# Smaller clears, a first half's search moved into waits, two casts moved back, and a scratch gather ahead of the real ones

## The chip, the core and the metric

The kernel runs on one core of one Trainium2 chip. The metric is the device time of one execution in microseconds, the median of the runs shown.

## The reference

A layer of gated cross attention is followed by a gated mixture of experts. x has 4 x 256 = 1024 tokens of 128 features; the context has 4 x 64 rows of 64 features; all is float32.

```python
# attention: 16 heads of 8, keys and values from the context
x = x + tanh(g_xattn) * ((softmax(q @ k.T * 8 ** -0.5) @ v) @ Wo.T)   # q from layernorm(x) @ Wq.T
# experts: E = 8, the two best per token
z = layernorm(x)
logits = z @ switch_w.T + switch_b
topw, sel = top_k(logits, 2); topw = softmax(topw)
out_e = (silu(z @ gate_w[e].T) * (z @ up_w[e].T)) @ down_w[e].T       # F = 352
x = x + tanh(g_ffn) * sum over the two chosen e of topw * out_e
```

## The kernel before, in words

Each engine (TensorE, VectorE, ScalarE, GpSimd, SyncE) has its own instruction list, written out by hand in the order in which it runs; semaphores join them. An instruction that waits holds up all that stands behind it on its engine.

**Opening.** SyncE loads x in three pieces (units of 2, 2 and 4 tiles of 128 tokens), then the weights of the experts in four pairs into w_raw. VectorE clears tiles first (L514 to L525: v_blk, ones_blk, h, xg, the unloaded corner of w_raw, then small ones) and only then takes the statistics of unit 0 (`ln1_moments`, L532 to L544). GpSimd raises the variance to -1/2 (`ln_rstd`, L324), VectorE normalises (`normalise`, L549). GpSimd also builds the block forms of keys and values: `key_block` (L328), `value_block` (L335); its list runs ln_rstd(0), key_block(0), ln_rstd(1), ln_rstd(2), then the rest of the key and value blocks, then four iotas and a mask.

**Attention.** For each of eight tiles TensorE makes scores, VectorE takes the maximum per head and subtracts it (`shift`, L568 and L570), ScalarE takes the exponential (L417), TensorE transposes, ScalarE copies the transpose (`probsT_copy`, L426). For each of four batches TensorE forms weighted values (L911) and VectorE divides by the sums (`heads`, L576 and L578). Into the same list of ScalarE are set eight casts of expert weights to float32r (`hi_weights`, L433), one per step; after each GpSimd subtracts to get the low part (`lo_weights`, L340).

**Routing.** The tokens form two halves of four tiles. For each half: projection and `residual` (L583), second statistics and moments (L532 to L544), GpSimd's `ln2_rstd` (L367), TensorE's transpose of x1 and the router's matmuls (`x1T_`, L941, `route`, L954), VectorE's `ln2_shift` (L595), `router` (L609 to L616), `top_two` (the two best: maxima L622, their difference L625, indices L627) and `counts` (L634 to L644). ScalarE stores normalised rows (`ln2`, L463) and takes tanh of the difference. Then TensorE's `ranks` count tokens across partitions, and VectorE's `lanes`, `block_ends`, `blocks_of_pairs` and `experts_of_blocks` (L649 to L706) work out, for 23 blocks of 128 token-expert pairs, which row lies where and which expert each block has. `pair_rows` (L710) turns this into row numbers, on which GpSimd waits; `pair_shares` (L716 to L726) makes the weights of the pairs. TensorE reads the 23 experts into registers and multiplies to keep busy (`keep_warm`, L948) at three places.

**Experts.** For each block GpSimd gathers its 128 rows by an indirect DMA (L375); TensorE transposes them, multiplies by gate and up, transposes h, multiplies by down; ScalarE and VectorE convert and combine; VectorE sums into y (`y_sum`, L808); GpSimd scatters y to DRAM by an indirect DMA (L379). There are eight gather slots and eight scatter slots. GpSimd's list is: eight gathers, then gather(b + 8) and scatter(b - 2) in turn, then the scatters that are left. Behind the last scatter the pairs are loaded again and added to x1, and the output is stored.

## Time and profile before

| | |
|---|---|
| median of 3 runs (lowest to highest) | 144.92 us (144.72 to 145.41) |
| the profiled execution | 143.87 us, of which its span is 142.0 us |
| busy share of the span | TensorE 76%, VectorE 73%, GpSimd 55%, ScalarE 44% |
| mean granted clock of TensorE | 0.867 of full speed |
| chain of work that ended last | TensorE 49%, VectorE 24%, ScalarE 10%, issue 8%, DMA 4%, GpSimd 2% |

The span runs from the first instruction to the last. In the rows further down all times are microseconds from the span's start unless they are marked ns; an instruction's row gives its start, its length, its engine, the source line, the operation, output and input tiles and how many were merged. A bracket at the end gives the idle time of the engine ahead of it and who ended it ("issue": nothing that the profile shows). PE is TensorE, PEld its weight loads, DVE is VectorE, ACT ScalarE, POOL GpSimd, SP SyncE; a q behind it is the engine's sequencer or queue. Clear of those, the busy share of the page by 40 slices of 3.55 us shows how the engines take turns:

```profile
PE   5648999798976635969329799999999999982000
DVE  6886679999969967689970477887788788762053
POOL 4063960868686922000047777777777877787000
PEclk9975589999999995556986999999999999999555
```

Each digit is a tenth of the slice; the last line is the granted clock of TensorE, where 5 is its lower level, 1.2 GHz, and 9 stands for nine tenths of its upper level, 2.4 GHz, or more.

### The profile page before, as it was taken

To read this page: it belongs to the slowest core of one execution; us is meant where nothing else is said; L and a number is where in the kernel's file an instruction comes from. 1 tells how busy PE (TensorE), PEld (TensorE's weight loads), DVE (VectorE), ACT (ScalarE), POOL (GpSimd) and SP (SyncE) were. 2 spreads that over 40 slices of the span, in tenths; PEclk is the share of its full clock that TensorE was granted. 3 is DMA by queue.
4 is the path that set the end of the run, shared out by engine and by line. 5 is a ranking of instruction groups with operands and counts; after the bars stand their busy time and mean duration, and the time that the engine had idled before them with its cause. 6 is when DMAs were issued, how large, how long until landed. Compare 5 with 4: busy or idle time off the path is not lost.

```text
span 142.0 us, 2461 instructions
## 1 busy us (share of the span) xinstructions
PE 107.3 (76%) x753; PEld 86.1 (61%) x753; DVE 104.0 (73%) x294; ACT 62.5 (44%) x127; POOL 78.6 (55%) x90
## 2 busy tenths in 40 slices
PE   5648999798976635969329799999999999982000
PEld 5434426364755423847227789999999999972000
DVE  6886679999969967689970477887788788762053
ACT  3112249988979603520000455565655556440000
POOL 4063960868686922000047777777777877787000
PEclk9975589999999995556986999999999999999555
DMA  4899950000000000450001222121221122111293
GB/s 108 162 297 356 332 189 0 5 0 0 0 0 7 0 0 0 143 152 3 0 9 53 55 55 55 51 46 39 59 43 37 46 48 42 37 41 32 60 273 111
DMA packets 10878, 10.46 MB, mean 74 GB/s; under 512 B 1902, under 2 KB 9203, under 8 KB 10866
## 3 DMA queue, kind: packets, MB, share of 16 engines
q1 hardware_dynamic: 8146, 7.09, 16.9%
q0 software_dynamic: 1472, 2.56, 7.6%
q10 hardware_dynamic: 1248, 0.66, 1.7%
q8 instruction: 7, 0.11, 0.4%
q14 instruction: 5, 0.04, 0.1%
HBM read 7.68 MB, written 3.08 MB: 76 GB/s over the span
## 4 chain that ended last, share of the span: by engine, by line
PE 49%; DVE 24%; ACT 10%; issue 8%; DMA 4%; POOL 2%; ACTq 1%; POOLq 0%; DVEq 0%
PE banks L1055 5%; PE banks L1046 5%; PE banks L1048 5%; PE banks L1067 5%; PE banks L1047 5%; ACT probsT L426 4%; PE banks L911 4%; PE banks L1069 4%; DMA y_pairs<-y_rows 3%; PE banks L879 3%; PE banks L948 3%; DVE rden L576 2%; ACT w L433 2%; PE banks L1031 2%; DVE in_lane L667 2%
## 5 line engine op out<-in xcount | busy, mean ns | idle before, releaser
L375 POOL DMA_INDIRECT xg<-x_rows,rows x23 | 22.3, 970 | 22.4 <-DVE rows L710 15.7
L379 POOL DMA_INDIRECT y_rows<-y,rows x23 | 23.0, 1000 | 7.0 <-issue 5.8
L340 POOL TENSOR_TENSOR w<-w_raw,w 128x1088 fp32r<-128x1088 f32 x8 | 20.0, 2506 | 9.3 <-ACT w L433 9.3
L796 DVE SCALAR_TENSOR_TENSOR h<-silu,share,banks 128x352 f32<-128x352 f32 x23 | 13.3, 579 | 6.1 <-ACT silu L485 6.1
L1046 PE MATMUL banks<-w,xg_hi 128*128 x46 | 16.8, 364 | 0.8 <-DVE xg_lo L791 0.8
L801 DVE TENSOR_TENSOR h_lo<-banks,h_hi 128x384 fp32r<-128x384 f32 x23 | 12.8, 557 | 5.3 <-ACT h_hi L489 5.3
L481 ACT CAST xg_hi<-banks 128x128 fp32r<-128x128 f32 x23 | 6.0, 267 | 22.7 <-PE banks L1031 22.5
L948 PE MATMUL banks<-w 128*128 128x512 f32 x34 | 13.2, 560 | 2.6 <-issue 2.6
L489 ACT CAST h_hi<-banks 128x384 fp32r<-128x384 f32 x23 | 11.1, 481 | 9.2 <-PE banks L1055 9.2
L1048 PE MATMUL banks<-w,xg_lo 128*128 x46 | 15.0, 325 | 0.0
L1047 PE MATMUL banks<-w,xg_hi 128*128 x46 | 14.8, 323 | 0.0
L1067 PE MATMUL banks<-w,h_hi 128*128 x69 | 14.0, 311 | 0.6 <-DVE y L808 0.6
L485 ACT ACTIVATE silu<-banks 128x352 f32<-128x352 f32 x23 | 10.7, 466 | 6.3 <-PE banks L1048 6.3
L948 PEld LDWEIGHTS banks<-w 128*128 128x128 f32 x34 | 9.5, 290 | 4.9 <-issue 2.7
L1055 PE MATMUL banks<-ident,h 128*128 128x128 f32 x69 | 11.4, 274 | 0.6 <-DVE h_lo L801 0.5
L568 DVE TENSOR_REDUCE row_max<-banks 128x16 f32<-128x1024 f32 x8 | 9.7, 1216 | 2.5 <-PE banks L879 2.4
L879 PE MATMUL banks<-k_blk,qT 64*128 64x512 f32 x32 | 10.9, 765 | 0.5 <-ACT qT L412 0.5
L1067 PEld LDWEIGHTS banks<-w,h_hi 128*128 128x128 f32 x69 | 9.8, 190 | 1.0 <-issue 0.8
L808 DVE TENSOR_REDUCE y<-banks 128x128 f32<-128x256 f32 x23 | 9.5, 414 | 1.1 <-PE banks L1069 1.1
L1069 PE MATMUL banks<-w,h_lo 128*128 x69 | 10.2, 257 | 0.0
L570 DVE TENSOR_TENSOR probs<-banks,row_max 128x1024 f32<-128x1024 f32 x8 | 9.8, 1224 | 0.3
L1046 PEld LDWEIGHTS banks<-w,xg_hi 128*128 128x128 f32 x46 | 9.1, 199 | 1.0 <-issue 1.0
(149 smaller groups left out, 222.0 us busy)
## 6 DMA issues: line engine op xcount, KB each, us to landing
w_raw<-experts_w SPq DMA_DIRECT2D x4, 960.0 KB, 8.9
x_rows<-xn SPq DMA_DIRECT2D x4, 256.0 KB, 2.6
y_pairs<-y_rows SPq DMA_DIRECT2D x4, 128.0 KB, 3.2
y_pairs<-y_rows ACTq DMA_DIRECT2D x4, 128.0 KB, 3.7
out<-x SPq DMA_DIRECT2D x4, 128.0 KB, 1.8
w_raw<-experts_tail SPq DMA_DIRECT2D x4, 96.0 KB, 8.8
xg<-x_rows,rows POOLq DMA_INDIRECT x23, 2.7
y_rows<-y,rows POOLq DMA_INDIRECT x23, 2.3
```

Source lines behind the costliest of these rows:

```text
L340: pool.tensor_tensor(w[:, e, 1], w_raw[:, e, 1], f32(w[:, e, 0]), ALU.subtract).then_inc(w_lo_ready, 1)
L375: pool.indirect_dma_start(xg[:, b % GATHERED], None, x2_rows, bass.IndirectOffsetOnAxis(rows[:, b:b + 1], 0)).then_inc(gathered[b % GATHER ...
L379: pool.indirect_dma_start(y_rows, bass.IndirectOffsetOnAxis(rows[:, b:b + 1], 0), y[:, b % SCATTERED], None, bounds_check=PAIRS_ALL - 1, o ...
L796: dve.scalar_tensor_tensor(h[:, b % 2, 0:FF], silu[:, b % 2], share[:, b:b + 1], banks[:, GU_BANK + 2 * (b % 2) + 1, 0:FF], ALU.mult, ALU. ...
L879: mm = pe.matmul(banks[:, SCORES + HALVES * (j % 2) + s], qT[rows, j * P:(j + 1) * P], k_blk[rows, b].rearrange("p h k -> p (h k)"), start ...
L948: pe.matmul(banks[:, WARM_BANK], w[:, 0, 0, 0:P], w[:, 0, 0, 0:512], start=True, stop=True)
L1046: pe.matmul(dst, xg_hi[:, b % 2], weights(b, 0, m * FF, FF), start=True, stop=False)
L1047: pe.matmul(dst, xg_hi[:, b % 2], weights(b, 1, m * FF, FF), start=False, stop=False)
L1048: pe.matmul(dst, xg_lo[:, b % 2], weights(b, 0, m * FF, FF), start=False, stop=True).then_inc(done, 1)
L1055: mm = pe.transpose(banks[:, HT_BANK, c * BLOCK:(c + 1) * BLOCK], h[:, b % 2, c * P:(c + 1) * P], ident[:])
L1067: pe.matmul(both, h_hi[:, b % 2, c], pair, start=(c == 0), stop=False)
L1069: mm = pe.matmul(both[:, 1], h_lo[:, b % 2, c], weights(b, 0, 2 * FF + c * D, D), start=False, stop=(c == KC - 1))
```

## The change

VectorE's clears of h and xg cover only what is needed, and the clear of w_raw is GpSimd's. Of `top_two` the two parts are named `highest` and `indices`; the first half's router, highest, indices and counts stand earlier in VectorE's list. The last two weight casts stand behind the first x1T copy on ScalarE, and their low parts, each in two pieces, behind ln2_rstd(0) on GpSimd. GpSimd makes lanes_b and below_b. experts_i is made after the row numbers. shares_by_lane stands ahead of the third group of warm matmuls, ranks(0) ahead of the first, and two groups are shorter. Ahead of GpSimd's wait for the row numbers stands one indirect gather of 128 times row 0 of the switch weights into a tile that nothing reads.

```diff
-WARM = (8, 16, 10)
+WARM = (6, 16, 4)
...
+        first_row = sb("first_row", [P, 1], U32)
+        sw_copies = sb("sw_copies", [P, E])
...
+            pool.wait_ge(mask_ready, 2)
+            pool.memset(w_raw[TAIL:P, :, 1, HEAD:ROW], 0.0).then_inc(w_pads_cleared, 1)
+            pool.wait_ge(w_pads_cleared, 1)
...
-            def lo_weights(e):
+            def lo_weights(e, parts=1):
                 pool.wait_ge(w_hi_ready, e + 1)
-                pool.tensor_tensor(w[:, e, 1], w_raw[:, e, 1], f32(w[:, e, 0]), ALU.subtract).then_inc(w_lo_ready, 1)
+                for n in range(parts):
+                    some = slice(n * ROW // parts, (n + 1) * ROW // parts)
+                    ins = pool.tensor_tensor(w[:, e, 1, some], w_raw[:, e, 1, some], f32(w[:, e, 0, some]), ALU.subtract)
+                ins.then_inc(w_lo_ready, 1)
...
-            for e in range(E):
+            pool.wait_ge(iotas_ready, 1)
+            pool.tensor_copy(lanes_b[:], iota_s[:]).then_inc(lanes_ready, 1)
+            pool.wait_ge(below_set, 1)
+            pool.tensor_copy(below_b[:], below[:]).then_inc(below_ready, 1)
+            for e in range(E - 2):
                 lo_weights(e)
...
-            for g in range(NG):
-                ln2_rstd(g)
+            ln2_rstd(0)
+            for e in range(E - 2, E):
+                lo_weights(e, 2)
+            ln2_rstd(1)
...
+            pool.memset(first_row[:], 0).then_inc(first_row_ready, 1)
+            pool.wait_ge(first_row_ready, 1)
+            pool.indirect_dma_start(sw_copies[:], None, switchT, bass.IndirectOffsetOnAxis(first_row[:], 0)).then_inc(sw_copies_gathered, 16)
+            pool.wait_ge(sw_copies_gathered, 16)
             pool.wait_ge(pads_cleared, 1)
             pool.wait_ge(x2_stored, 64)
...
-                if 1 <= j <= E:
+                if 1 <= j <= E - 2:
                     hi_weights(j - 1)
...
+            x1T_copy(0)
+            for e in range(E - 2, E):
+                hi_weights(e)
             act.activation(table_scrap[:], tanh_g[:], ACT.Silu)
-            x1T_copy(0)
-            x1T_copy(1)
             ln2(0)
             tanh_of_gap(0)
+            x1T_copy(1)
             ln2(1)
             tanh_of_gap(1)
...
-            dve.memset(h[:], 0.0)
-            dve.memset(xg[:], 0.0)
-            dve.memset(w_raw[TAIL:P, :, 1, HEAD:ROW], 0.0)
+            dve.memset(h[:, :, FF:FP], 0.0)
+            dve.memset(xg[0:1, 0], 0.0)
...
             ln2_moments(0)
-            dve.wait_ge(iotas_ready, 4)
-            dve.tensor_copy(lanes_b[:], iota_s[:]).then_inc(lanes_ready, 1)
-            dve.wait_ge(below_set, 1)
-            dve.tensor_copy(below_b[:], below[:]).then_inc(below_ready, 1)
             dve.wait_ge(sums_done, 1)
             dve.tensor_copy(sw_sum[:], banks[:, SW_SUM_BANK, 0:E]).then_inc(sums_copied, 1)
             dve.wait_ge(sums_copied, 1)
             logits_mean(0)
             heads(NB - 1)
+            ln2_shift(0)
+            router(0)
+            highest(0)
             residual(1)
             ln2_statistics(1)
             ln2_moments(1)
-            ln2_shift(0)
-            router(0)
             logits_mean(1)
+            indices(0)
+            counts(0)
             ln2_shift(1)
             router(1)
-            top_two(0)
-            counts(0)
-            top_two(1)
+            highest(1)
+            indices(1)
             counts(1)
...
             pair_rows()
+            experts_as_integers()
             pair_shares()
...
+            ranks(0)
             keep_warm(WARM[0])
-            ranks(0)
             ranks(1)
...
+            shares_by_lane()
             keep_warm(WARM[2])
-            shares_by_lane()
```

## Rows read from the trace of the kernel before

**Rows 1.** Timeline, GpSimd, 71 to 132: start, length, instruction, [idle before, releaser].
```profile
72.62 1.21 POOL L375 DMA_INDIRECT xg<-x_rows,rows  x1 [15.72 <-DVE rows L710]
74.14 0.95 POOL L375 DMA_INDIRECT xg<-x_rows,rows  x1 [0.30 <-issue]
...
130.67 0.98 POOL L379 DMA_INDIRECT y_rows<-y,rows  x1 [0.31 <-issue]
```

**Rows 2.** Waits, GpSimd, 71 to 132: us in total, times, longest.
```profile
POOL y_rows L379 <- issue: 5.8, 19, 0.3
```

**Rows 3.** Timeline, VectorE, 71 to 131.
```profile
71.55 0.16 DVE L710 TENSOR_SCALAR rows<-banks 128x23 uint32<-128x23 f32 x1
...
84.83 0.41 DVE L808 TENSOR_REDUCE y<-banks 128x128 f32<-128x256 f32 x1
...
129.41 0.42 DVE L808 TENSOR_REDUCE y<-banks 128x128 f32<-128x256 f32 x1 [1.09 <-PE banks L1069]
```

**Rows 4.** Timeline, all engines, 0 to 24.
```profile
4.41 0.91 DVE L518 MEMSET w_raw<- 32x1024 f32 x1 [0.25 <-issue]
...
5.88 0.42 DVE L532 BATCH_NORM_STATS2 stats<-x 128x6 f32<-128x128 f32 x2
...
7.66 1.04 POOL L328 TENSOR_TENSOR k_blk<-kT,half_mask 128x512 f32<-128x512 f32 x1
7.71 1.33 DVE L549 TENSOR_SCALAR xn<-x,mv,rstd 128x128 f32<-128x128 f32 x2 [0.67 <-POOL rstd L324]
...
12.46 1.11 DVE L549 TENSOR_SCALAR xn<-x,mv,rstd 128x128 f32<-128x128 f32 x4 [0.65 <-POOL rstd L324]
...
13.87 0.60 POOL L335 TENSOR_TENSOR v_blk<-v_in,pair_mask 128x64 f32<-128x64 f32 x2 [1.45 <-ACT v_in L438]
...
18.91 1.22 DVE L568 TENSOR_REDUCE row_max<-banks 128x16 f32<-128x1024 f32 x1 [1.00 <-PE banks L879]
```

**Rows 5.** DMA issues, 0 to 12: count, KB each, median us to landing.
```profile
x<-x SPq DMA_DIRECT2D x2, 128.0 KB, 2.6
```

**Rows 6.** Timeline, all engines, 40 to 72.
```profile
43.42 1.11 ACT L433 CAST w<-w_raw 128x1088 fp32r<-128x1088 f32 x1
...
44.61 4.99 POOL L340 TENSOR_TENSOR w<-w_raw,w 128x1088 fp32r<-128x1088 f32 x2 [1.26 <-ACT w L433]
...
45.34 1.80 DVE L544 TENSOR_SCALAR var_eps<-mv 128x4 f32<-128x4 f32 x1
...
46.52 1.07 PE L911 MATMUL banks<-probsT,ones_blk 128*32 128x256 f32 x16
...
47.19 2.50 DVE L761 CAST below_b<-below 128x128 bf16<-128x128 f32 x1
...
49.56 1.00 POOL L367 TENSOR_TENSOR rstd<-var_eps,minus_half 128x4 f32<-128x4 f32 x1
...
49.80 0.19 DVE L601 TENSOR_TENSOR mean_part<-mv,sw_sum 128x32 f32<-128x32 f32 x1
49.91 1.75 DVE L576 RECIPROCAL rden<-banks 128x256 f32<-128x256 f32 x1
...
53.53 0.75 DVE L583 SCALAR_TENSOR_TENSOR x<-banks,tanh_g,x 128x512 f32<-128x512 f32 x1 [1.42 <-PE banks L924]
...
58.10 0.19 DVE L609 TENSOR_TENSOR centred<-banks,mean_part 128x32 f32<-128x32 f32 x1 [1.01 <-PE banks L954]
...
58.66 0.36 DVE L622 MAX8 top<-logits 128x8 f32<-128x8 f32 x4
...
60.74 0.36 DVE L622 MAX8 top<-logits 128x8 f32<-128x8 f32 x4
...
62.82 0.20 DVE L649 TENSOR_TENSOR rank_e<-upto,banks 128x32 f32<-128x32 f32 x1
```

**Rows 7.** Windows, 8 to 9: engines in the page's order, then PEclk, DMA, GB/s.
```profile
8.00:9.00 1.00, 0.00 (x0) 0.00 (x0) 1.00 (x3) 0.00 (x0) 0.70 (x1) 0.83 0.93 346
```

**Rows 8.** Page, costliest groups: busy us, mean ns, idle before.
```profile
L948 PE MATMUL banks<-w 128*128 128x512 f32 x34 | 13.2, 560 | 2.6 <-issue 2.6
```

More of the change, by code:

```diff
@@ L203, in build @@
         zeroed, ident_ready, mask_ready = sem("zeroed"), sem("ident_ready"), sem("mask_ready")
-        iotas_ready, below_set, lanes_ready, below_ready, pads_cleared = sem("iotas_ready"), sem("below_set"), sem("lanes_ready"), sem("below_ready"), sem("pads_cleared")
+        iotas_ready, below_set, lanes_ready, below_ready = sem("iotas_ready"), sem("below_set"), sem("lanes_ready"), sem("below_ready")
+        pads_cleared, w_pads_cleared = sem("pads_cleared"), sem("w_pads_cleared")
         exponent_ready, consts_ready = sem("exponent_ready"), sem("consts_ready")
@@ L218, in build @@
         stats2_ready, mv2_ready, var2_ready, rstd2_ready = sem("stats2_ready"), sem("mv2_ready"), sem("var2_ready"), sem("rstd2_ready")
-        no_row_stored = sem("no_row_stored")
+        no_row_stored, first_row_ready, sw_copies_gathered = sem("no_row_stored"), sem("first_row_ready"), sem("sw_copies_gathered")
         x2_ready, x1T_done, x1T_copied, x2_stored = sem("x2_ready"), sem("x1T_done"), sem("x1T_copied"), sem("x2_stored")
@@ L429, in hi_weights @@
             def hi_weights(e):
-                act.wait_ge(pads_cleared, 1)
+                act.wait_ge(w_pads_cleared, 1)
                 act.wait_ge(w_loaded[e // PER_LOAD], 16)
@@ L617, in router, with highest @@
                                   swb[:].unsqueeze(1).to_broadcast([P, GT, E]), ALU.add).then_inc(logits_ready, 1)
-            def top_two(g):
+            def highest(g):
                 dve.wait_ge(logits_ready, g + 1)
@@ L625, in top_two, with indices @@
                 dve.tensor_tensor(gap[:, of_group(g)], top[:, of_group(g), 0], top[:, of_group(g), 1], ALU.subtract).then_inc(gap_ready, 1)
+            def indices(g):
                 for t in range(g * GT, (g + 1) * GT):
@@ L704, in experts_of_blocks, with experts_as_integers @@
                 dve.tensor_reduce(experts_f[:], passed[:], AX.X, ALU.add).then_inc(experts_f_ready, 1)
+            def experts_as_integers():
                 dve.wait_ge(experts_f_ready, 1)
```

## The prediction

> **What bounds the kernel now.** The chain of waits on the page gives TensorE 49%, and the share of busy time gives it 76%, so one would look at TensorE first. The timeline of GpSimd says something else. From 72.62 us to the start of the last scatter at 130.67 us GpSimd issues 23 gathers and 23 scatters [rows 1], and the waits of that stretch show no more than 0.3 us ahead of any of them, mostly under "issue" [rows 2]; the few under other names are 0.3 as well. So it issues without a pause, about 59 us for 46 instructions, and TensorE's loop lies inside that. VectorE has the last y ready at 129.41 + 0.42 = 129.83, 0.84 us ahead of the last scatter [rows 1, 3]. The end of the kernel therefore follows the moment when the row numbers are ready (71.55 + 0.16 = 71.71, [rows 3]) plus the GpSimd queue plus a tail of 142.0 - 131.65 = 10.35 us, which the change does not touch. Whatever TensorE gains after the row numbers is worth nothing. So I ask of each edit only whether `rows` comes earlier, and whether the queue of 46 begins sooner after it. The stages ahead of that, in order: an opening in which VectorE's clears hold its first statistics back (5.88, [rows 4]), an attention loop from 18.91 in which ScalarE and VectorE run without gaps, and a routing stretch on VectorE.
>
> **Opening.** The clears of h and xg shrink and the clear of w_raw goes to GpSimd, which has only masks to make before VectorE's first variance. I price its memset at the 0.91 us of VectorE's [rows 4]; it lies beside the load of x and the statistics, and would cost only what it took beyond some 2 us. VectorE is then free at about 3.3, and x has landed at 0.79 + 2.6 = 3.4 (issue time of the first load plus [rows 5]). So the statistics start at 3.45 instead of 5.88, and xn, 1.83 later as before, at 5.28. Before, the first two xn instructions took 1.33 (7.71 to 9.04) because GpSimd's k_blk (7.66 to 8.70) ran beside them; four later ones with GpSimd idle took 1.11, 0.28 each [rows 4]. k_blk waits for a copy that ends after 5.28, so xn now escapes it and ends at 5.85, 3.2 us earlier.
>
> What does that collide with? The moments of the second unit now lie beside k_blk, whose end their var_eps has to await: I charge half of 1.04, 0.5. From the first xn pair to the last four xn 12.46 - 9.04 = 3.42 passed; now they start at 5.85 + 3.42 + 0.5 = 9.8. Before, GpSimd was idle then, since v_blk came only at 13.87. Now the values are copied earlier too, and both start on the same reciprocal deviation. The four xn share the time with v_blk (0.30 each) and k_blk (1.04). If they alternate, the four wait for 0.3 + 0.3 + 1.04 + 0.3 = 1.9 and end at 9.8 + 1.1 + 1.9 = 12.8. The first two shifts follow: one row_max and one probs, 2.5 with the small instruction ahead, so the second row_max, which opens the gapless loop, stands at 15.5 instead of 18.91. With rounding for TensorE between, **3.3 us** gained. Bounds: with no collision the four end at 10.9 and the gain is 5.3. If GpSimd runs its whole row of four v_blk pairs and three k_blk first (4 x 0.6 + 3 x 1.04 = 5.5), they end at 16.4 and the gain is nothing. I take the alternation, because var_eps at 45.34 got its turn exactly at the seam between two GpSimd instructions (44.61 + 2.5 = 47.1, [rows 6]). TensorE's clock fell from full to half speed in the 9th microsecond, in which TensorE did nothing [rows 7]; that idle time is gone, but another one may follow while TensorE waits for the last xn. With the half clock there, the second scores end at about 15.8: 0.3 less gain, inside the range.
>
> **Attention loop.** Nothing in it is shortened until its end, so it shifts as a whole. The two last casts (1.1 each, [rows 6]) leave ScalarE's queue. The one at 43.42 stood ahead of the last probsT copies, so the last weighted values end at 47.59 - 0.9 = 46.7.
>
> **From there to the routing.** Before, the reciprocal after them started at 49.91, because var_eps (1.80) and below_b (2.50) waited for GpSimd's casts of 2.5 each [rows 6]. Both casts of constants go to GpSimd's idle time, and at var_eps GpSimd is now idle. Reciprocal at 46.8: 3.1 earlier. Between 58.66 and 60.74 stood search and counts of the first half, 2.08, in the serial end; they go into waits. The router (0.56, from 58.10 to 58.66), the four maxima (0.36) and two small instructions (0.2 each, like mean_part) go ahead of residual(1), which waited 1.42 for TensorE; the rest of the 2.08, 1.5, goes where VectorE waited 1.01 and where the router's 0.56 has just left [rows 6]. So lanes, before at 62.82, could come 3.1 + 2.08 = 5.2 earlier.
>
> But the delayed casts now run on GpSimd from about 46.7 for 5.0 us (four pieces of 1.25), just where shift, router and gap of the first half stand. No row shows an instruction with two SBUF operands beside such a cast. Bounds: mean_part took a normal 0.19 beside GpSimd's rstd (49.56 to 50.56), then nothing is lost; var_eps, as small, with all operands in SBUF and beside the very cast in question, waited for its end, then these instructions get one turn per piece, and the maximum is found only when the last piece ends: 46.7 + 5.0 and 0.3 for VectorE's own turns is 52.0, and with logits, maxima and gap (0.75) residual(1) starts at 52.8. Without the blocking it starts as long after the reciprocal as before, 53.53 - 49.91 = 3.6, at 50.4. So 2.4 to 2.5 lost. Nearest is var_eps, the same GpSimd instruction. So **2.7 us** gained, 5.2 at best.
>
> The Trainium skill (SBUF, section "Who interferes with whom") says that a VectorE instruction with two SBUF inputs contends with a GpSimd instruction that reads SBUF, and the one issued second waits for the whole of the first. By that rule the sum is the one with 2.7, but the trace disagrees with its letter at mean_part, which by the rule would have waited until 50.56 and did not [rows 6]; by that row alone the gain would be 5.2.
>
> **Row numbers first.** experts_i goes behind rows: 0.09 earlier; I take **0.1**.
>
> **Scratch gather.** The first gather started 72.62 - 71.71 = 0.91 after its row numbers and took 1.21; the second 0.30 and 0.95 [rows 1]. Extra: 0.87. If a first use is what costs, the scratch gather (done while GpSimd waits idle for 15.7 us, so it hides) takes it away; if VectorE's casts beside it cost, nothing goes. I take **0.5**, bounds 0 and 0.87. A rule bears on it: the Trainium skill (SBUF, section "SBUF: two separate sides") has GpSimd unable to write descriptors while VectorE runs a two-port instruction. By it the 0.87 would stay, since those VectorE instructions stay, and the sum would be 6.1; no row tells the two apart.
>
> **Warm matmuls and shares order.** Eight matmuls of 13.2 / 34 = 0.39 us of busy time [rows 8] less and shares first: TensorE starts its loop over 1 us sooner against the row numbers. GpSimd's queue hides all of it: worth nothing.
>
> **Sum.** 3.3 + 2.7 + 0.1 + 0.5 = 6.6. The profiled execution: 143.87 - 6.6 = 137.3, span 135.4. The timed median is 1.05 above the profiled execution, so 144.92 - 6.6 = 138.3.
>
> **Rivals.**
> A, small VectorE instructions pass beside the casts (mean_part speaks for it, var_eps against): 3.3 + 5.2 + 0.6 = 9.1, 135.8.
> B, no collision at the last four xn, because the values come late or VectorE wins the port each time: 5.3 + 2.7 + 0.6 = 8.6, 136.3. A and B together 133.7.
> C, GpSimd wins it each time and the opening gains nothing: 141.6. Against it stands the seam at 47.1.
> D, slower: the loop starts at half clock because only four warm matmuls stand ahead, and TensorE, not GpSimd, ends last. A block costs 2.03 at full clock ((129.41 - 84.83) / 22, [rows 3]) and about twice that at half. TensorE has 0.84 of room, 1 more from its earlier start, and the 6.6 gained: it decides from four cold blocks on; with ten it would be 2.03 x 10 - 8.4 = 12 slower, 157. Against it: TensorE is busy nearly all of the loop, and the loop's slices of the page show full clock.
> That the scratch gather warms nothing is in the forecast's range: 138.8.
>
> **Chances.** Forecast 0.45 (137.5 to 139.3), A 0.22, B 0.18 (both together counted there), C 0.08, D 0.04, others 0.03. The range reaches over A and B and half-way to C: 134.2 to 140.6. About 0.5% (0.7 us) is what a measurement can tell: all but D, a far worse C and unknowns are faster.
>
> **What will show it.** First statistics near 3.45; the last four xn stretched beside v_blk and k_blk; var_eps(0) at 0.17; shift, scaled and logits of the first half one per cast piece, or not stretched (A); first gather 0.3 to 0.5 after rows and 0.95 long; GpSimd without gaps to the last scatter. A gap ahead of a scatter that waits for y would prove the bound wrong, and with it the claim that TensorE's gain is worth nothing.

## The result: 5.8% faster; the sum came out, several of its terms did not

The changed kernel takes 136.88 us (median of four runs, 136.05 to 137.5) against 145.16 for the kernel before in the same comparison; the ratio is 0.9423, 95% interval 0.9354 to 0.9492. The forecast was 138.3, with a range of 134.2 to 140.6. The profiled execution went from 143.87 to 137.5 us, its span from 142.0 to 135.7: 6.3 less in the span where 6.6 stood in the sum. The medians lie further apart (8.3) because the profiled execution of before is faster than each of the four runs compared here and that of after is the slowest of its own. One thing that differs between executions of one kernel, TensorE's clock, is shown below. In clears_only, lo7_after_gap and after_again single slower runs are left out of the ratio (the medians are over all runs), and the profiles of the last two are of such a run, so only single steps are read from them.

The page of the changed kernel, GpSimd's busy share and TensorE's granted clock by 40 slices of 3.39 us:

```profile
POOL 7276937777776916000577868778777787786000
PEclk9999999999999965589655899999999999999655
```

GpSimd's idle stretch ahead of its gathers is shorter (11.96 instead of 15.72, with the scratch gather ahead of it), and the clock line dips around the routing as before. In the opening it no longer dips, which misleads, as the next view shows.

Timeline of the opening, all engines (start, length, instruction, idle before and releaser), for [rows 4]:

```profile
3.27 0.49 DVE L552 BATCH_NORM_STATS2 stats<-x 128x6 f32<-128x128 f32 x2 [0.24 <-DMA x<-x]
...
5.18 0.60 DVE L569 TENSOR_SCALAR xn<-x,mv,rstd 128x128 f32<-128x128 f32 x2 [0.69 <-POOL rstd L330]
...
5.28 1.22 PE L864 MATMUL banks<-ctxT_sb,wkv 64*128 64x256 f32 x2
...
7.05 1.05 POOL L334 TENSOR_TENSOR k_blk<-kT,half_mask 128x512 f32<-128x512 f32 x1 [1.91 <-ACT kT L421]
7.05 1.97 PE L871 MATMUL banks<-wkv,ctxT_sb 64*64 64x128 f32 x16
...
9.77 1.11 DVE L569 TENSOR_SCALAR xn<-x,mv,rstd 128x128 f32<-128x128 f32 x4 [0.38 <-POOL rstd L330]
...
15.29 1.22 DVE L588 TENSOR_REDUCE row_max<-banks 128x16 f32<-128x1024 f32 x1
```

Statistics start at 3.27 instead of 5.88, the first two xn take 0.60 for both instead of 1.33, since k_blk now starts only after them, and the second row_max stands at 15.29 instead of 18.91: 3.62 gained. The two matmuls of the keys take 1.22 here; in before, with the granted clock at its upper level there, they took 0.69. The sixteen matmuls of the values take 1.97 here, and as long in before, where the granted clock between 9 and 12 us was 0.50:

```profile
9.71 1.97 PE L848 MATMUL banks<-wkv,ctxT_sb 64*64 64x128 f32 x16
```

In other profiles of the same opening code (unsplit, below) they take 1.09. So TensorE runs at half speed in this opening although the clock line says full.

Timeline of routing, VectorE and GpSimd, for [rows 6]:

```profile
41.71 0.17 DVE L564 TENSOR_SCALAR var_eps<-mv 128x4 f32<-128x4 f32 x1
...
42.94 5.21 POOL L348 TENSOR_TENSOR w<-w_raw,w 128x544 fp32r<-128x544 f32 x4
43.02 1.76 DVE L596 RECIPROCAL rden<-banks 128x256 f32<-128x256 f32 x1 [0.82 <-PE banks L934]
...
45.15 0.44 DVE L615 SCALAR_TENSOR_TENSOR mean_rstd<-mv,rstd 128x4 f32<-128x4 f32 x1
...
45.72 1.20 DVE L633 TENSOR_TENSOR scaled<-centred,rstd 128x32 f32<-128x32 f32 x1
46.95 1.25 DVE L636 TENSOR_TENSOR logits<-scaled,swb 128x32 f32<-128x32 f32 x1
...
48.74 0.75 DVE L603 SCALAR_TENSOR_TENSOR x<-banks,tanh_g,x 128x512 f32<-128x512 f32 x1
...
56.07 0.20 DVE L671 TENSOR_TENSOR rank_e<-upto,banks 128x32 f32<-128x32 f32 x1
...
64.67 0.18 DVE L734 TENSOR_SCALAR rows<-banks 128x23 uint32<-128x23 f32 x1
```

var_eps passes in 0.17 (1.80 before). The reciprocal starts at 43.02, 27.7 after the second row_max, where it was 31.0 before. Then mean_rstd, scaled and logits take 0.44, 1.20 and 1.25 instead of 0.15 to 0.19: each ends where one of GpSimd's four cast pieces ends (the subtractions for the low parts, 42.94 to 48.15, 1.3 each). residual(1) starts 5.72 after the reciprocal, before it was 3.62. Lanes start at 56.07.

Timeline of GpSimd from the row numbers on, for [rows 1]:

```profile
65.65 0.95 POOL L390 DMA_INDIRECT xg<-x_rows,rows  x1 [11.96 <-DVE rows L734]
66.90 1.21 POOL L390 DMA_INDIRECT xg<-x_rows,rows  x1 [0.30 <-issue]
68.42 0.94 POOL L390 DMA_INDIRECT xg<-x_rows,rows  x1 [0.30 <-issue]
...
79.85 1.02 POOL L394 DMA_INDIRECT y_rows<-y,rows  x1 [0.49 <-issue]
...
124.15 0.98 POOL L394 DMA_INDIRECT y_rows<-y,rows  x1 [0.54 <-issue]
```

The first and the last y of VectorE, for [rows 3]:

```profile
78.62 0.41 DVE L831 TENSOR_REDUCE y<-banks 128x128 f32<-128x256 f32 x1
...
122.95 0.42 DVE L831 TENSOR_REDUCE y<-banks 128x128 f32<-128x256 f32 x1 [1.09 <-PE banks L1092]
```

The row numbers are ready at 64.67 + 0.18 = 64.85 instead of 71.71. The first gather now takes 0.95, but the second 1.21. The first scatter has 0.49 ahead of it and the last 0.54, where 0.30 is usual.

Read in three stretches, the profiles of all kernels but shares_late (a single run, below) give this table. A is the start of the second row_max (the opening), B the time from there to the start of lanes (attention and routing), D the time from the row numbers' end to the start of the last scatter (expert loop). Between lanes and the row numbers' end lie 8.8 to 8.9 in all.

| kernel | A | B | D | median us | ratio to before (95%) |
|---|---|---|---|---|---|
| before | 18.91 | 43.91 | 58.96 | 145.16 | |
| after | 15.29 | 40.78 | 59.30 | 136.88 | 0.9423 (0.9354 to 0.9492) |
| clears_only | 15.15 | 44.65 | 60.14 | 141.74 | 0.9721 (0.9632 to 0.981) |
| no_scratch | 15.31 | 40.78 | 59.39 | 137.58 | 0.9501 (0.9441 to 0.9562) |
| lo7_after_gap | 15.11 | 38.81 | 59.22 | 133.61 | 0.9214 (0.9141 to 0.9286) |
| casts_in_loop | 15.39 | 42.14 | 58.87 | 138.08 | 0.9493 (0.9416 to 0.9571) |
| warm_old | 13.59 | 40.78 | 59.62 | 136.28 | 0.9397 (0.9304 to 0.949) |
| search_late | 15.26 | 39.44 | 59.62 | 135.47 | 0.9308 (0.9209 to 0.9406) |
| lo7_xn_warm | 13.02 | 39.09 | 58.88 | 133.14 | 0.9174 (0.9097 to 0.9251) |
| after_again | 14.99 | 41.98 | 59.35 | 136.95 | 0.9458 (0.9371 to 0.9546) |
| xn_wait | 13.04 | 40.77 | 59.57 | 135.32 | 0.9374 (0.9313 to 0.9436) |
| unsplit | 14.03 | 40.71 | 59.57 | 137.53 | 0.9533 (0.9473 to 0.9593) |
| lo7_xn_warm_up20 | 13.07 | 38.60 | 58.87 | 133.87 | 0.9274 (0.9217 to 0.9331) |

The times of one kernel spread by 0.6 to 2.6 us. A spreads from 13.59 to 15.39 among the kernels with the opening code of after, and D from 58.87 to 59.62 among those with its expert loop and warm groups. B is steadier: 40.71 to 40.78 in after and the four kernels of the table whose edit does not touch that stretch or leaves it as long, though 41.98 in after_again. So a step is judged by its own column and not by the median, where the two differ, and a difference in A or D inside those spreads is not put down to an edit.

### The profile page after: what moved, and what is told of

The parts are those of the page before. It is cut to its first block, busy times and chain, and to the rows that moved or that the text cites. A ratio compares the mean times of both kernels' runs of the same rounds, so it can differ in the third digit from the quotient of the medians.

```text
span 135.7 us, 2449 instructions
## 1 busy us (share of the span) xinstructions
PE 105.6 (78%) x745; PEld 85.3 (63%) x745; DVE 99.6 (73%) x291; ACT 62.7 (46%) x127; POOL 81.5 (60%) x97
## 4 chain that ended last, share of the span: by engine, by line
PE 50%; DVE 16%; ACT 11%; DMA 8%; issue 7%; POOL 4%; ACTq 1%; POOLq 0%; DVEq 0%
ACT probsT L445 6%; PE banks L934 6%; PE banks L1069 5%; PE banks L1071 5%; PE banks L1070 5%; PE banks L1078 5%; PE banks L1090 5%; PE banks L1092 4%; DMA y_pairs<-y_rows 3%; POOL y_rows L394 3%; DMA xg<-x_rows,rows 3%; PE banks L860 3%; PE banks L902 2%; PE banks L1054 2%; ACT w L452 2%
## 5 line engine op out<-in xcount | busy, mean ns | idle before, releaser
L348 POOL TENSOR_TENSOR w<-w_raw,w 128x1088 fp32r<-128x1088 f32 (+1 forms) x10 | 20.2, 2038 | 6.6 <-ACT w L452 6.6
L1069 PE MATMUL banks<-w,xg_hi 128*128 x46 | 17.6, 383 | 0.1
L1071 PE MATMUL banks<-w,xg_lo 128*128 x46 | 15.5, 337 | 0.0
L1070 PE MATMUL banks<-w,xg_hi 128*128 x46 | 15.4, 336 | 0.0
L902 PE MATMUL banks<-k_blk,qT 64*128 64x512 f32 x32 | 10.0, 703 | 0.5 <-ACT qT L431 0.5
L1069 PEld LDWEIGHTS banks<-w,xg_hi 128*128 128x128 f32 x46 | 9.7, 211 | 0.4 <-issue 0.4
L1078 PEld LDWEIGHTS banks<-ident,h 128*128 128x128 f32 x69 | 9.0, 143 | 1.4 <-DVE h_lo L824 1.0
L971 PE MATMUL banks<-w 128*128 128x512 f32 x26 | 9.8, 539 | 0.0
```

Source lines behind the costliest of these rows:

```text
L348: ins = pool.tensor_tensor(w[:, e, 1, some], w_raw[:, e, 1, some], f32(w[:, e, 0, some]), ALU.subtract)
L902: mm = pe.matmul(banks[:, SCORES + HALVES * (j % 2) + s], qT[rows, j * P:(j + 1) * P], k_blk[rows, b].rearrange("p h k -> p (h k)"), start ...
L1069: pe.matmul(dst, xg_hi[:, b % 2], weights(b, 0, m * FF, FF), start=True, stop=False)
L1070: pe.matmul(dst, xg_hi[:, b % 2], weights(b, 1, m * FF, FF), start=False, stop=False)
L1071: pe.matmul(dst, xg_lo[:, b % 2], weights(b, 0, m * FF, FF), start=False, stop=True).then_inc(done, 1)
L1078: mm = pe.transpose(banks[:, HT_BANK, c * BLOCK:(c + 1) * BLOCK], h[:, b % 2, c * P:(c + 1) * P], ident[:])
```

## The experiments

**clears_only: the clears alone, on the kernel before.**

```diff
-            dve.memset(h[:], 0.0)
-            dve.memset(xg[:], 0.0)
-            dve.memset(w_raw[TAIL:P, :, 1, HEAD:ROW], 0.0)
+            dve.memset(h[:, :, FF:FP], 0.0)
+            dve.memset(xg[0:1, 0], 0.0)
...
+            pool.memset(w_raw[TAIL:P, :, 1, HEAD:ROW], 0.0).then_inc(w_pads_cleared, 1)
```

> The kernel before with the clears alone changed. Theory: the 3.6 us by which the second row_max came earlier (18.91 before, 15.29 after) are all the clears', and the attention loop only hands them on. So the second row_max near 15.3, the row numbers near 68.1 and a time near 141.4 (ratio 0.975). Rival: the attention loop or the casts eat part of it, then row numbers at 69 or later and 142.5 or more.

141.74 us. The opening's gain is the clears' (A 15.15), the row numbers come at 68.68, and the time is as expected. But the way is another one than in the changed kernel's profile. Timeline of VectorE:

```profile
6.48 0.99 DVE L546 TENSOR_SCALAR var_eps<-mv 128x2 f32<-128x2 f32 x1
...
10.02 1.89 DVE L551 TENSOR_SCALAR xn<-x,mv,rstd 128x128 f32<-128x128 f32 x4 [0.65 <-POOL rstd L327]
...
15.15 1.23 DVE L570 TENSOR_REDUCE row_max<-banks 128x16 f32<-128x1024 f32 x1 [0.78 <-PE banks L881]
```

Here TensorE's clock was up at the keys (0.70), so the values came early, and the collision that the prediction described is there: var_eps waits for k_blk (0.99 instead of 0.17), and the last four xn take 1.89 instead of 1.11. TensorE then idles for 2.09, its granted clock falls to 0.50 in the 12th microsecond, and the second row_max comes hardly sooner than with half speed all along. B is 0.74 longer than before, so part of the gain is lost: the reciprocal starts 31.0 after the second row_max as before, but residual(1) follows 4.37 later instead of 3.62. These 0.75 are the projection's, whose eight matmuls took 2.08 in all against 1.32 before, as TensorE ran at half speed. D is 1.18 longer too: TensorE began its loop 8.98 after the row numbers (7.77 before), with the granted clock at 0.50 through the warm matmuls ahead of it, and the last scatter waited for the last y.

**after_again: the changed kernel once more.** No edit.

> The changed kernel itself, once more, for a second profile beside the other three. Theory 'the clock's rise differs from run to run': the same code shows a second row_max anywhere from 13.6 (clock up from the keys on, last four xn 1.9 long) through 15.1 to 15.3 (half clock, xn 1.1 long), and times from 135 to 137.5. Rival: the kernels differ in their opening, and this one shows 15.3 with xn of 1.1 again.

136.95 us (135.94 to 137.99). Keys 0.67, the last four xn 1.89, second row_max 14.99: the same code opens in two ways, so the opening differs by execution and not by kernel. A third way is in warm_old and unsplit, with xn of 1.90 and a clock that is up from the values on: second row_max at 13.59 and 14.03. In unsplit the keys still take 1.22 and the values only 1.09. The expected 13.6 to 15.3 held to 0.1 for these kernels. This profile of after_again has a loss that was not expected and that no other shows: its third row_max comes at 19.07, 4.08 after the second (2.4 to 2.6 elsewhere), with the granted clock at 0.50 from 12 to 18 us, and B is 1.2 longer.

**xn_wait: value blocks behind the last xn.**

```diff
             pool.wait_ge(v_copied, 1)
+            pool.wait_ge(xn_ready, 3)
```

> The changed kernel with value blocks behind the last xn and nothing else. Theory: the last four xn take 1.1 whatever the clock; with an early clock the second row_max then stands near 13.0 (13.6 to 15.1 without the wait), at half clock at 15.3. Time 134.8 to 136.9, by the clock. Rival: the later value blocks hold up the first weighted values, and the row numbers come later than the second row_max says.

The ratio is 0.9374 beside 0.9458 for after_again on the same chip; the intervals overlap. Timeline of VectorE:

```profile
9.56 1.11 DVE L570 TENSOR_SCALAR xn<-x,mv,rstd 128x128 f32<-128x128 f32 x4 [0.38 <-POOL rstd L330]
...
13.04 1.21 DVE L589 TENSOR_REDUCE row_max<-banks 128x16 f32<-128x1024 f32 x1
```

With the clock up and no collision the second row_max stands at 13.04, and B is 40.77, so the later value blocks hold nothing up. The opening can thus lose 2 us in two ways: at full clock GpSimd's value blocks stand in the way of xn, at half clock TensorE is late itself. The wait takes away the first; no profile shows it at half clock. All four runs lie within 0.8 us.

**casts_in_loop: the last two casts and their low parts back where they were.**

```diff
-            for e in range(E - 2):
+            for e in range(E):
                 lo_weights(e)
...
             ln2_rstd(0)
-            for e in range(E - 2, E):
-                lo_weights(e, 2)
             ln2_rstd(1)
...
-                if 1 <= j <= E - 2:
+                if 1 <= j <= E:
                     hi_weights(j - 1)
...
             x1T_copy(0)
-            for e in range(E - 2, E):
-                hi_weights(e)
```

> The changed kernel with the last two casts and their low parts back in the loop, as before. Theory: moving them gained 0.9 us at the last weighted values and lost 2.1 us to the port, so taking the move back costs little or gains: var_eps(0) waits for a cast, the reciprocal starts near 44.0 instead of 43.0, but scaled and logits take 0.19 each and residual(1) starts near 48.4 instead of 48.74; time 136.5 to 137.0. Rival: the move is worth the 3 us of the earlier reciprocal, then 138.5 or more.

138.08 us; B is 42.14, 1.36 longer. The theory missed, and the rival's 138.5 is not reached either. Timeline of VectorE:

```profile
41.80 1.80 DVE L560 TENSOR_SCALAR var_eps<-mv 128x4 f32<-128x4 f32 x1
...
43.71 2.36 DVE L617 TENSOR_TENSOR mean_part<-mv,sw_sum 128x32 f32<-128x32 f32 x1
45.99 1.74 DVE L592 RECIPROCAL rden<-banks 128x256 f32<-128x256 f32 x1
```

var_eps waits for one cast, as before; then mean_part, with two operands in SBUF, takes 2.36 and ends with the next cast, and the reciprocal, which needs neither, stands behind it in VectorE's list until 45.99. I had let it start at 44.0, because I counted var_eps alone. So moving the casts is worth 1.4 us, even though their new place costs 2.1.

Behind the row numbers this profile differs from after's, with the same warm groups and the same loop code. Timeline of TensorE:

```profile
73.15 0.32 PE L1066 MATMUL banks<-w,xg_hi 128*128 x1
```

In the first block the matmuls of gate and up take 0.32 here and 0.49 in after. The granted clock is back at its upper level when the block starts, the first y comes 12.34 after the row numbers (14.18 in after), the last scatter has its usual 0.30 ahead of it, and D is 58.87.

**lo7_after_gap: the last expert's low part waits for the first half's gap.**

```diff
-            for e in range(E - 2, E):
-                lo_weights(e, 2)
+            lo_weights(E - 2, 2)
+            pool.wait_ge(gap_ready, 1)
+            lo_weights(E - 1, 2)
```

> The changed kernel, but GpSimd's low part of the last expert waits until VectorE has the first half's gap. Theory 'one turn per piece': scaled and logits were held to the ends of two pieces of the last expert (1.20 and 1.25 us long); now they take 0.19 each, the gap comes about 46.9 instead of 48.8, and residual(1) starts near 47.0. Then the last expert's pieces lie beside residual and statistics, which read at most one SBUF operand, and only var_eps(1) waits for their end, near 49.6 instead of 50.84. Lanes 1.1 to 1.3 earlier, time 135.7. Rival: the 1.2 us are not the port's but something else of these instructions, then they stay and nothing is gained, 136.9.

133.61 us. Timeline, VectorE in routing:

```profile
45.55 0.19 DVE L634 TENSOR_TENSOR scaled<-centred,rstd 128x32 f32<-128x32 f32 x1
45.78 0.19 DVE L637 TENSOR_TENSOR logits<-scaled,swb 128x32 f32<-128x32 f32 x1
...
46.58 0.75 DVE L604 SCALAR_TENSOR_TENSOR x<-banks,tanh_g,x 128x512 f32<-128x512 f32 x1
...
48.68 0.62 DVE L565 TENSOR_SCALAR var_eps<-mv 128x4 f32<-128x4 f32 x1
```

scaled and logits take 0.19 each with GpSimd idle beside them (as they do in lo7_xn_warm with the same edit), residual(1) starts 3.74 after the reciprocal, and var_eps(1) alone waits, 0.45. B falls by 1.97, as much as this 1.98: TensorE still does the second half's x1 transposes and router matmuls at half speed (1.12 and 1.85, as in after). The expected 1.1 to 1.3 had let var_eps(1) end near 49.6 and all behind it shift with it; it ended at 49.30, and its 0.45 then lay in the 0.54 that VectorE waits in after for the second half's router matmuls. So the 2.1 us were GpSimd's casts, and one wait in GpSimd's list removes nearly all of it.

**unsplit: the last two low parts in one piece each.**

```diff
-                lo_weights(e, 2)
+                lo_weights(e)
```

> The changed kernel with the last two low parts in one piece each (2.5 us) instead of two of 1.25. Theory 'one turn per piece': mean_rstd waits for the first piece's end near 45.5, scaled for the second's near 48.1 (2.3 us long), logits then takes 0.19, and residual(1) stands at 48.5 to 48.8 as now. So the split is worth nothing, 136.9. Rival: VectorE needs three turns of 2.5, residual(1) at 50 or later, 138 or more.

B is 40.71, the same as with the split. Timeline of VectorE:

```profile
44.31 2.34 DVE L633 TENSOR_TENSOR scaled<-centred,rstd 128x32 f32<-128x32 f32 x1
46.68 0.19 DVE L636 TENSOR_TENSOR logits<-scaled,swb 128x32 f32<-128x32 f32 x1
...
47.41 0.75 DVE L603 SCALAR_TENSOR_TENSOR x<-banks,tanh_g,x 128x512 f32<-128x512 f32 x1
```

One turn per piece: scaled waits 2.34 for the whole last piece and logits none. residual(1) starts 5.66 after the reciprocal (5.72 with the split). The ratio of 0.9533 beside 0.9458 for after_again does not resolve it, as the intervals overlap.

**search_late: the first half's router, search and counts back in the serial end.**

```diff
+            x1T_copy(1)
             ln2(0)
             tanh_of_gap(0)
-            x1T_copy(1)
...
             heads(NB - 1)
-            ln2_shift(0)
-            router(0)
-            highest(0)
             residual(1)
             ln2_statistics(1)
             ln2_moments(1)
+            ln2_shift(0)
+            router(0)
             logits_mean(1)
+            ln2_shift(1)
+            router(1)
+            highest(0)
             indices(0)
             counts(0)
-            ln2_shift(1)
-            router(1)
             highest(1)
```

The edit also puts ScalarE's second x1T copy back ahead of ln2(0), as before.

> The changed kernel with the first half's router, maxima, indices and counts back behind the second half's router, as before, and the casts left where the change puts them. Theory 'the two moves cancel': the search then is 2.1 us longer in the serial end, but residual(1) no longer stands behind shift, scaled and logits, which the casts' pieces hold up for 2.1, and starts near 46.6 instead of 48.74. Lanes near 56.0 as now, time 136.9 (within 0.4). Rival: the search in waits is a gain of its own of about 2 us, then 138.9.

135.47 us, B 39.44, 1.34 shorter than with the search in the waits. Timeline of VectorE:

```profile
46.45 0.75 DVE L603 SCALAR_TENSOR_TENSOR x<-banks,tanh_g,x 128x512 f32<-128x512 f32 x1 [1.25 <-PE banks L947]
...
54.70 0.20 DVE L671 TENSOR_TENSOR rank_e<-upto,banks 128x32 f32<-128x32 f32 x1
```

The two moves do more than cancel, so the theory missed, the other way than its rival. The search in the serial end costs its 2.1, but residual(1) starts 3.47 after the reciprocal instead of 5.72, and TensorE is still at full speed for the second half's x1 transposes (0.66 busy, 1.12 in after) and router matmuls (1.03, 1.85 in after). By B of this one profile, this part of the change, with the casts where they stand, is a loss of 1.3 us; the ratio (0.9308 beside 0.9423) does not resolve it. lo7_after_gap keeps it and takes the casts out of its way, and is 0.6 shorter still.

**no_scratch: without the scratch gather.**

```diff
-            pool.indirect_dma_start(sw_copies[:], None, switchT, bass.IndirectOffsetOnAxis(first_row[:], 0)).then_inc(sw_copies_gathered, 16)
-            pool.wait_ge(sw_copies_gathered, 16)
```

> The changed kernel without the scratch gather. Theory 'VectorE beside it': a gather takes 1.21 instead of 0.95 when VectorE's pair_shares lie beside it, whether or not a gather ran before. Then the scratch gather is worth about 0.1, time 137.0, the third gather starts 3.6 to 3.7 us after the row numbers. Rival 'first use': the first gather starts 0.9 after the row numbers and takes 1.21, and the second gather still takes 1.21 as it does with the scratch gather, so the third starts at 3.9 and the time is 137.3 or more.

D is 59.39 instead of 59.30. Timeline of GpSimd:

```profile
65.78 1.22 POOL L390 DMA_INDIRECT xg<-x_rows,rows  x1 [13.65 <-DVE rows L730]
67.31 0.95 POOL L390 DMA_INDIRECT xg<-x_rows,rows  x1 [0.30 <-issue]
```

The first gather starts 0.92 after the row numbers (0.80 with the scratch gather) and takes 1.22, the second takes 0.95; the third starts 3.70 after them instead of 3.57. The scratch gather is worth 0.13 at the third gather, near the 0.1 of the theory, and its first gather takes the 1.22 of the rival; the next run tells the two apart. The 0.7 us between the medians lies inside what the intervals leave open.

**shares_late: VectorE idle beside the first three gathers.**

```diff
             experts_as_integers()
+            dve.wait_ge(gathered[2], 16)
             pair_shares()
```

> The changed kernel, but VectorE's pair_shares wait until the third gather has landed, so that VectorE is idle beside the first three gathers; TensorE's loop starts some 5 us later, so the total time is not the point. Theory 'VectorE beside it': the second gather takes 0.95 instead of 1.21. Rival 'order of use': the second takes 1.21 again, with VectorE idle. Both: the first starts 0.78 to 0.80 after the row numbers, as every indirect DMA that waits for VectorE; if VectorE's small casts were what delays it, it starts at 0.5 or less.

142.25 us in a single run, and the loop's later start makes the time no measure of it. Timeline of GpSimd, with VectorE's shares_of:

```profile
51.11 1.22 POOL L399 DMA_INDIRECT sw_copies<-switchT,first_row  x1 [0.30 <-POOL first_row L397]
64.31 0.95 POOL L390 DMA_INDIRECT xg<-x_rows,rows  x1 [11.97 <-DVE rows L734]
65.56 0.94 POOL L390 DMA_INDIRECT xg<-x_rows,rows  x1 [0.30 <-issue]
...
70.49 1.31 DVE L750 TENSOR_TENSOR shares_of<-in_block,w_parts 128x1104 f16<-128x1104 f16 x1
70.55 2.06 POOL L390 DMA_INDIRECT xg<-x_rows,rows  x1 [0.30 <-issue]
```

With VectorE idle the second gather takes 0.94. So its 1.21 in the changed kernel is VectorE's, and shares_of (1.31 long) is what runs there. The moved shares_of shows how: the gather that now starts just behind its start takes 2.06 and ends at 72.61, 0.81 after shares_of (71.80). In after shares_of runs from 65.99 to 67.30, the second gather starts at 66.90 and ends at 68.11, again 0.81 after it, and so it is, within 0.01, in the second gather of the ten profiles with a scratch gather and shares_of in its usual place. Such a gather is held up until shares_of ends. One that starts first is not: in no_scratch the first gather starts 0.24 ahead of shares_of and ends 0.33 ahead of its end.

The first gather starts 0.81 after the row numbers: the small casts do not delay it. And the scratch gather itself takes 1.22 or 1.23 in all eleven profiles that have one, with shares_of nowhere near it: the first indirect DMA of a kernel is 0.27 longer. The scratch gather thus saves 0.27 of a first use and 0.12 of the start, and in the changed kernel the 0.27 comes back, because the second gather now starts inside shares_of, 0.40 ahead of its end.

**warm_old: the warm matmuls as many as before.**

```diff
-WARM = (6, 16, 4)
+WARM = (8, 16, 10)
```

> The changed kernel with the three groups of warm matmuls as long as before (8, 16, 10), shares still ahead of the third. Theory 'TensorE ends last by a little': an indirect DMA that waits for VectorE starts 0.78 us after VectorE's end, so the last scatter (124.15) waited for the last y (123.37) and not for the queue (123.91); the two cold blocks at the loop's start cost TensorE more than the shorter group gave. With ten warm matmuls the loop starts later, near 9 us after the row numbers, but at full clock: last y near 59 us after the rows or later, last scatter 0.3 to 1 later, 137.2 to 137.9. Rival, as the prediction had it, 'GpSimd's queue ends last whatever TensorE does': last scatter 59.1 to 59.3 after the rows as before, time unchanged, 136.9.

TensorE's loop starts 8.69 after the row numbers and at full clock (0.33 and less for most matmuls of the first block, 0.49 in after), as expected, and the first y comes 14.50 after them. D is 59.62, 0.32 longer than after's, which is no more than D varies by itself. The time missed its forecast: the median of 136.28 is lower than after's, and A is 1.70 earlier in its profile, which this edit cannot touch. The last y and the last scatter:

```profile
121.57 0.42 DVE L831 TENSOR_REDUCE y<-banks 128x128 f32<-128x256 f32 x1 [1.09 <-PE banks L1092]
```

```profile
122.77 0.98 POOL L394 DMA_INDIRECT y_rows<-y,rows  x1 [0.54 <-issue]
```

121.57 + 0.42 = 121.99, and the scatter starts 0.78 later. This 0.78 is the same in after (123.37 to 124.15), no_scratch (123.47 to 124.25), clears_only (128.04 to 128.82), lo7_after_gap (121.14 to 121.92) and after_again (124.31 to 125.09). In all of these the last scatter waits for the last y, that is for TensorE's loop, and not for GpSimd's queue.

**lo7_xn_warm: the two reorderings together, and 26 warm matmuls in the second group.**

```diff
-WARM = (6, 16, 4)
+WARM = (6, 26, 4)
...
+            pool.wait_ge(xn_ready, 3)
...
+            pool.wait_ge(gap_ready, 1)
```

> The changed kernel with three edits: the last expert's low part behind the first half's gap (133.6 by itself), value blocks behind the last xn, and 26 warm matmuls in the second group instead of 16. Theory: the last four xn take 1.1 whatever the clock, and where TensorE starts at full clock, the second row_max comes near 13.9 instead of 15.1 (at half clock 15.3 stays); the longer group keeps the clock up to the loop, so the first blocks run at full clock and the queue of GpSimd alone ends the kernel, 0.2 to 0.4 less. Time 132.0 to 133.3. Rival: the opening is bound by TensorE in either case and the clock falls in the register loads all the same, 133.6.

133.14 us, ratio 0.9174 (0.9097 to 0.9251): this beats both kernels. Beside lo7_after_gap (0.9214) the ratio resolves nothing. A is 13.02, as with the wait alone and earlier than the 13.9 expected, and D is 58.88. The end of it, last y and last scatter:

```profile
118.46 0.43 DVE L833 TENSOR_REDUCE y<-banks 128x128 f32<-128x256 f32 x1 [1.09 <-PE banks L1094]
```

```profile
119.78 0.98 POOL L396 DMA_INDIRECT y_rows<-y,rows  x1 [0.30 <-issue]
```

118.89 + 0.78 = 119.67 lies ahead of 119.78, the scatter has its usual 0.30 ahead of it, and the queue alone ends the kernel. The part on the clock missed in one point: the first gate matmuls still took 0.49 each, so the clock had fallen all the same. That the longer group shortens D is not shown: casts_in_loop has the same D (58.87) with the shorter one.

**lo7_xn_warm_up20: lo7_xn_warm with 20 transposes ahead of the keys.**

```diff
-WARM_UP = 16
+WARM_UP = 20
```

> The best kernel so far (133.1) with 20 transposes ahead of the keys instead of 16. Theory: TensorE's clock is then up at the keys in every run; keys 0.85 later but all that follows at full clock, second row_max 13.0 to 13.4, time 132.8 to 133.3 with less spread. Rival: the clock was up in those runs anyway, and the 0.85 is simply lost, second row_max near 13.9, 134.0.

133.87 us, ratio 0.9274 (0.9217 to 0.9331), so no gain; the intervals of the two overlap. A is 13.07, the same as with 16. The spread is no narrower (132.86 to 134.1). Neither story is right: the keys come only 0.34 later, hidden, and what the four others of its runs lost is not known, since the one profile is of the fastest of them. In it the first gate matmuls take 0.32, where lo7_xn_warm with the same 26 has 0.49.

## Why the prediction came out as it did

**The sum: near, and partly by luck.** Ahead of the row numbers 6.1 was forecast (3.3 + 2.7 + 0.1) and 6.86 measured (3.62 + 3.13 + 0.11). Behind them D was to fall by the scratch gather's 0.5 and rose by 0.34, and the tail behind the last scatter's end grew from 10.35 to 10.57. The errors of 0.76 one way and of 0.84 and 0.22 the other leave 6.3 against 6.6.

**The end follows the row numbers: right in the main, wrong in its margin.** The row numbers came 6.86 earlier and the last scatter 6.52 earlier. But "0.84 us ahead of the last scatter" was no room. The 0.78 that an indirect DMA needs after VectorE's end was not in the working; 129.83 + 0.78 = 130.61 left 0.06 of room before [rows 1, 3]. So the step "whatever TensorE gains after the row numbers is worth nothing" fails, by the sign that the prediction itself had named, a scatter that waits for y: TensorE held the first scatter up by 0.19 and the last by 0.24. D is 0.43 shorter in casts_in_loop, where no y was late.

**Warm matmuls: priced at nothing; what they are worth stays open.** TensorE's loop did start 1.2 sooner against the row numbers (71.42 - 64.85 = 6.57, before 7.77), but its first two blocks ran at half clock, and the first y came 14.18 after the rows instead of 13.53. That is rival D in small: two cold blocks, with far less room than the prediction gave it. It is not shown to be the shorter groups' doing: with the same groups the loop of casts_in_loop was at full clock from its first block (first y after 12.34), with the full groups the first y came after 14.50 (warm_old), and with 26 in the second group one profile shows half clock there and the other full clock. How the clock stands when the loop starts differs, and no run here tells by what.

**Opening: 3.3 forecast, 3.62 measured, by another way.** The clears, the statistics (3.45 forecast, 3.27 measured) and the first xn (5.28 and 5.18) went as worked out. The collision of the last four xn was sized wrongly and is not in the profile of after at all: where it happens it costs 0.8 (1.89 in place of 1.11), not the 1.9 that strict alternation gave. In the profile of after TensorE at half speed held the first scores back to 12.73 instead, which the prediction had priced only as a late addition. Two wrong terms gave nearly the right sum, which is luck. Rival B, no collision, needed the clock as well: with both, A is 13.0 (xn_wait), 5.9 gained.

**Attention's end and the casts: right.** The reciprocal came 3.3 earlier against the loop (forecast 3.1); with the casts back it is 2.9 later (casts_in_loop). The small instructions of the first half got one turn per cast piece, with 2.1 lost at residual(1) against 2.4 to 2.5 forecast, and from there to lanes it took 1.96 less against 2.08; the stretch B gained 3.13 against 2.7. Taking var_eps as the nearest row, and not mean_part beside rstd [rows 6], was the decisive choice; rival A is refuted by 1.20 and 1.25. The Trainium skill (SBUF — State Buffer, section "Who interferes with whom") has VectorE instructions with two SBUF inputs wait for a GpSimd instruction that reads SBUF; scaled and logits here, and mean_part with 2.36 in casts_in_loop, agree. Its letter, that the whole instruction holds the port, does not hold for GpSimd's power (ln2_rstd, 1.02 long): mean_part takes 0.22 beside it in after too.

What the prediction did not see is the balance of the two moves. It summed 3.1 for the reciprocal, 2.08 for the search and 2.5 lost, as if one change; in the profile of search_late the search's move, with the casts at their new place, loses 1.3 by itself.

**Scratch gather: 0.5 forecast, 0.1 measured.** The step that failed is the 0.87 of extra time: 0.78 of the first gather's 0.91 is what every indirect DMA that waits for VectorE shows. What was left was 0.12 and 0.27, and VectorE's shares_of took the 0.27 back. The Trainium skill (SBUF — State Buffer, section "SBUF: two separate sides") has GpSimd unable to write descriptors while VectorE runs a two-port instruction. By that rule the 0.87 would stay, and all but 0.13 of it did, though most of that, 0.78 - 0.30 = 0.48, is the usual start behind VectorE. The traces agree that a gather is held up until a VectorE instruction ends (2.06 in shares_late, 1.21 in after), but shares_of has two inputs, both in SBUF, and no run here tells whether it is the rule that holds the gather up.

**Row numbers first: right.** 8.89 from lanes to the row numbers before, 8.78 after: 0.11.

**Rivals.** C did not come: the opening gained 3.62. A and B together are 133.8 by the prediction's own terms (144.92 - 11.1), where it wrote 133.7. The new places of the shares and of ranks(0) were not tried by themselves.

## What to carry to other kernels

Before an engine is called the bound because it issues without a pause, take the time from the other engine's end to its start from a row where it surely waited, and set the margin against that: 0.84 us of room was 0.06. When two engines hold each other up, ask which small instructions a move puts beside a long one, and order both lists: here one wait on GpSimd was worth 2 us. And judge an edit by the stretch that it can touch; the median of a kernel whose opening varies by 2 us does not resolve the rest.

## What the hardware showed that was not expected

An indirect DMA starts 0.77 to 0.82 us after the end of the VectorE instruction that it waits for (0.91 or 0.92 where it is the first of the kernel), and mostly 0.30 after the one ahead of it in its queue. The first indirect DMA of a kernel takes 1.21 to 1.23 us, later ones 0.94 to 1.02, but one that starts while VectorE's shares_of runs ends 0.81 or 0.82 after it (1.21 or 1.22, and 2.06 in shares_late). TensorE's rise to its higher clock after the start varies between executions of the same kernel: the keys' two matmuls, from 5.0 or 5.3 us on, took 0.67 in one profile of the changed kernel and 1.22 in another, and in the latter the first scores, at 10.65, still took 2.08 (1.13 in unsplit) while the profile gave the granted clock as full.
